# Normalising tiles 1 to 15 of h on GpSimd, and the last self term behind the last main product, in a graph layer on one Trainium2 core

## The chip, the cores and the metric

The kernel runs on one core of a Trainium2 chip. The metric is the device time of one execution in microseconds, the median of several runs. The engines of the core are TensorE (PE in the profile, PEld for its weight loads), VectorE (DVE), ScalarE (ACT), GpSimd (POOL) and SyncE (SP), which here issues the loads. Each engine works through its own queue in order; semaphores tie the queues together.

## The reference

```python
def ref(x, adj, W, b):                      # x 8192x128, adj 8192x8192, W 128x256, all float32
    m = mean(x, -1); v = var(x, -1)
    h = maximum((x - m) / sqrt(v + 1e-5), 0)
    neigh = adj @ h
    return x + h @ W[:, :128].T + neigh @ W[:, 128:].T + b
```

## The kernel before

**Tiling.** h has 64 tiles of 128 rows; the 8192 rows of the result are 16 groups of 512 columns (the result is kept transposed). `adj` arrives as 256 chunks of 128x2048 float32, 1 MB each, in five buffers `raw`. Chunks 0 to 127 (`ORDER`) go through the tiles of h and serve the first eight groups, two chunks per tile up to tile 59 (chunk 2t is the first that needs tile t, so tiles 1, 4, 8 and 12 are first needed by chunks 2, 8, 16 and 24). Chunks 128 to 255 serve the other eight groups, 16 chunks each.

**Products in three passes.** Each float32 operand is split in a high and a low part that TensorE reads in its float32r format. For a chunk ScalarE casts `raw` to `a_hi` (L241), VectorE subtracts, `a_lo = raw - a_hi` (L319, "the split"; it reads two tiles of SBUF), and TensorE makes four matmuls of h_hi with a_hi (L455), four of h_lo with a_hi (L458) and four of h_hi with a_lo (L464, "the third pass"). `a_hi` has three buffers, `a_lo` two. The first two chunks are split in halves (L235, L328).

**Making h.** x comes in batches (`BATCHES`): tiles 0-3, 4-7, 8-11, 12-15, then eight at a time. VectorE takes statistics (`gather`, L333 and L337, some tiles behind each of certain chunks), adds eps, ScalarE takes the root, and VectorE inverts it with a Newton step (`invert`, L350 to L359, the last of which writes `shift` and raises `norm_ready`). The inversions of batches 1, 2 and 3 stand behind the splits of chunks 4, 12 and 19. Then ScalarE's `normalise(k)` works on a part of the tiles (`PARTS`): one activation per tile, Relu(rstd * x + shift) (L249), into the ring `h` of eight tiles, then one cast of the whole part to `h_hi` (L268); VectorE's `normalised_lo(k)` subtracts, h_lo = h - h_hi (L369). A part of one tile is instead normalised twice, to `h_hi` and to `h`. Parts are tiles 0, 1, 2-3, 4-5, 6-7, then four at a time; ScalarE does the part that begins at tile a behind the cast of chunk 2a-2 and VectorE behind the split of chunk 2a-1.

**GpSimd.** Its queue holds nothing up to 337 us but four small fills. Then, for each group, it broadcasts a row of rstd and shift to 128 partitions (`spread`, L221, in the place of tiles of x that are used up) and stores the result of the group (L228).

**The end.** For each group but the last, TensorE makes a self term (w with the group's own h) and a projection (w with the sum) between chunks. For the last group `last_self_term` (six matmuls, L486 to L488, in banks 1 and 2) stands behind chunk 254, ahead of the last chunk. After chunk 255 ScalarE copies the sum from bank 0 in two halves to `h` (L308), TensorE projects each half (L560), VectorE adds bias and x (L447) and SyncE stores (L210).

Of the kernel before, what the change touches and what calls it, by code (L numbers as in the profile page):

```python
# [7 lines left out]
ALU = mybir.AluOpType  # L8
# [7 lines left out]
TILES = N // P  # L16
PER = 4
# [28 lines left out]
BATCHES = [(0, 4), (4, 8), (8, 12), (12, 16)] + [(a, a + 8) for a in range(16, TILES, 8)]  # L46
# [5 lines left out]
INVERT_AT = {i: c + (2 if i < 4 else 1) for i, c in GATHERED.items()}  # L52
X_AT = {3: 1, 6: 2, 12: 3, 18: 4} | {2 * BATCHES[i][0] - 21: i for i in range(5, len(BATCHES))}

PARTS = [(0, 1), (1, 2), (2, 4), (4, 6), (6, 8)] + [(a, a + PER) for a in range(8, TILES, PER)]
AHEAD = 2 * PER

NORMS_AT = 122
# [26 lines left out]
def graph_layer(nc, x, x_t, adj, w_t, bias, norms, out):  # L85
    with ExitStack() as ctx:
# [3 lines left out]
        def sem(name):  # L90
            return ctx.enter_context(nc.semaphore(name))

        base = sb("base", [P, TILES, D])
# [4 lines left out]
        h_hi = sb("h_hi", [P, TILES, D], F32R)  # L98
# [4 lines left out]
        h = sb("h", [P, AHEAD, D])  # L103
# [15 lines left out]
        rstd = sb("rstd", [P, TILES])  # L119
# [20 lines left out]
        newton_step = sem("newton_step")  # L140
        norm_ready = sem("norm_ready")
        h_ready = sem("h_ready")
        h_hi_ready = sem("h_hi_ready")
        h_lo_ready = sem("h_lo_ready")
        w_hi_ready = sem("w_hi_ready")
# [69 lines left out]
        @block.gpsimd  # L215
        def _(pool):
            def spread(q):
                pool.wait_ge(row_loaded[q % 2], 16 * (q // 2 + 1))
                if q:
                    pool.wait_ge(shifted_ready, q)  # L220
                nc.gpsimd.partition_broadcast(rows.rearrange("p n j -> p (n j)"),  # L221
                                              row[:, q % 2, :, :].rearrange("p n j -> p (n j)")).then_inc(rows_ready, 1)

            spread(0)
            for q in range(LAST):
                spread(q + 1)
                pool.wait_ge(out_ready, q + 1)
                pool.dma_start(out[q, :, :], strip_sb[:, q % SLOTS, :]).then_inc(out_stored[q % SLOTS], 16)  # L228

        @block.scalar  # L230
        def _(act):
            def split_half(n):
                half = slice(n % 2 * CHUNK // 2, (n % 2 + 1) * CHUNK // 2)
                act.wait_ge(raw_loaded[n // 2], loads(n // 2))
                nc.scalar.copy(a_hi[:, n // 2, half], raw[:, n // 2, half]).then_inc(hi_ready, 1)  # L235

            def split_hi(c):
                act.wait_ge(raw_loaded[c % RAW], loads(c))
                if c >= HI:
                    act.wait_ge(chunk_used, c - HI + 1)  # L240
                nc.scalar.copy(a_hi[:, c % HI, :], raw[:, c % RAW, :]).then_inc(hi_ready, 1)  # L241

            def root(i):
                a, b = BATCHES[i]
                act.wait_ge(var_ready, i + 1)
                nc.scalar.activation(std[:, a:b], var_eps[:, a:b], ACT.Sqrt).then_inc(std_ready, 1)  # L246

            def normal(place, t):
                return nc.scalar.activation(place, base[:, t, :], ACT.Relu, bias=shift[:, t:t + 1],  # L249
                                            scale=rstd[:, t:t + 1])  # L250

            def normalise(k):
                a, b = PARTS[k]
                place = slice(a % AHEAD, a % AHEAD + b - a)
                i = [n for n, (first, last) in enumerate(BATCHES) if first <= a < last][0]
                act.wait_ge(norm_ready, i + 1)
                if b > AHEAD:

                    act.wait_ge(h_lo_ready, sum(last <= b - AHEAD for _, last in PARTS))
                if b - a == 1:  # L260
                    normal(h_hi[:, a, :], a).then_inc(h_hi_ready, 1)
                    normal(h[:, a, :], a).then_inc(h_ready, 1)
                else:
                    for t in range(a, b):
                        mm = normal(h[:, t % AHEAD, :], t)
                    mm.then_inc(h_ready, 1)
                    act.wait_ge(h_ready, k + 1)
                    nc.scalar.copy(h_hi[:, a:b, :], h[:, place, :]).then_inc(h_hi_ready, 1)  # L268

            def bring_sum(q):  # L270
                act.wait_ge(chunk_used, summed(q))
                if q >= SUMS:
                    act.wait_ge(projected, q - SUMS + 1)
                nc.scalar.copy(n_hi[:, q % SUMS, :], psum[BANK_OF[q]][:]).then_inc(n_hi_ready, 1)

            def own_hi(q):
                act.wait_ge(shifted_ready, q + 1)
                if q:
                    act.wait_ge(projected, q)
                nc.scalar.activation(ht_hi[:], scaled, ACT.Relu).then_inc(ht_hi_ready, 1)  # L280

            root(0)
            split_half(0)
            normalise(0)
            split_half(1)
            split_half(2)
            normalise(1)
            split_half(3)
            for c in range(HALVED, CHUNKS):
                split_hi(c)  # L290
                for i in range(1, len(BATCHES)):
                    if c == INVERT_AT[i]:
                        root(i)
                for k, (a, b) in enumerate(PARTS):
                    if k >= 2 and c == max(2, 2 * a - 2):
                        normalise(k)
                if c == 80:
                    act.wait_ge(consts_loaded, 3 * 16)
                    nc.scalar.copy(w_hi[:], w[:]).then_inc(w_hi_ready, 1)
                for q in range(GROUPS):  # L300
                    if c == extract_at(q) and q < LAST:
                        bring_sum(q)
                    if c == finish_at(q) + 5:
                        own_hi(q)
            act.wait_ge(chunk_used, CHUNKS)
            act.wait_ge(h_lo_ready, len(PARTS))
            for n in range(2):
                nc.scalar.copy(h[:, 2 * n:2 * n + 2, :], psum[BANK_OF[LAST]][:, n * HALF:(n + 1) * HALF]  # L308
                               .rearrange("p (t d) -> p t d", t=2)).then_inc(half_sum_ready, 1)

        @block.vector
        def _(dve):
# [49 lines left out]
            def normalised_lo(k):  # L362
                a, b = PARTS[k]
                place = slice(a % AHEAD, a % AHEAD + b - a)
                dve.wait_ge(h_hi_ready, k + 1)
                if b - a == 1:

                    dve.wait_ge(h_ready, k + 1)
                nc.vector.tensor_tensor(h_lo[:, a:b, :], h[:, place, :], h_hi[:, a:b, :].bitcast(F32),  # L369
                                        ALU.subtract).then_inc(h_lo_ready, 1)  # L370

# [41 lines left out]
            for c in range(1, CHUNKS):  # L413
                if c >= HALVED:
                    split_lo(c)
                if c in GATHER:
                    a, b = GATHER[c]
                    for i in range(1, len(BATCHES)):
                        if a == BATCHES[i][0]:
                            dve.wait_ge(x_loaded[i], 16)  # L420
                    gather(a, b)
                for i in range(1, len(BATCHES)):
                    if c == GATHERED[i]:
                        add_eps(i)
                    if c == INVERT_AT[i]:
                        invert(i)
                for k, (a, b) in enumerate(PARTS):
                    if k >= 2 and c == max(2, 2 * a - 1 - (a == 2)):
                        normalised_lo(k)
                if c == 81:  # L430
                    dve.wait_ge(w_hi_ready, 1)
                    nc.vector.tensor_tensor(w_lo[:], w[:], w_hi[:].bitcast(F32), ALU.subtract).then_inc(w_lo_ready, 1)
                for q in range(GROUPS):
                    if c == finish_at(q) + 8 and q < LAST:
                        add_up(q)
                    if c == extract_at(q) and q < LAST:
                        sum_lo(q)
                    if c == finish_at(q) + 1:
                        scale(q)
                    if c == finish_at(q) + 2:  # L440
                        shift_over(q)
                    if c == finish_at(q) + 5:
                        own_lo(q)
# [8 lines left out]
        def _(pe):  # L452
# [77 lines left out]
            for c in range(HALVED, CHUNKS):  # L530
# [19 lines left out]
                for q in range(GROUPS):  # L550
                    if c == finish_at(q) + 6:
                        if q < LAST:
                            self_term(q)
                            project(q)
                        else:
                            last_self_term()
            for n in range(2):
                half = slice(n * HALF, (n + 1) * HALF)
                pe.wait_ge(half_sum_ready, n + 1)
# [30 lines left out]
```

## Time and profile before

| | us |
|---|---|
| median of three runs | 735.01 (734.35 to 735.67) |
| profiled execution | 734.65 |
| its span, first to last instruction | 732.7 |
| PE busy | 726.3 (99%) |
| DVE busy | 671.1 (92%) |
| ACT busy | 541.5 (74%) |
| POOL busy | 57.5 (8%) |

The span is shorter than the execution by what lies around the first and the last instruction. A busy TensorE is not one at its peak: its matmuls are pipelined, so its pace is read from the starts of successive groups. The granted TensorE clock is 1.00 in the whole span, and the DMA engines are busy all the time until some 20 us before the end.

### The profile page before, as it was taken

How to read it: one execution, taken by the hardware profiler on the slowest of the kernel's cores; microseconds unless marked ns; L12 is line 12 of the kernel's file. 1: busy time of each engine (PE TensorE's matmuls, PEld its weight loads, DVE VectorE, ACT ScalarE, POOL GpSimd, SP SyncE). 2: the span in 40 equal slices, each digit the busy share in tenths (PEclk: the TensorE clock that was granted, in tenths of full speed). 3: DMA queues.
4: the chain of work that ended last, by engine and by line, in shares of the span. 5: the costliest groups of instructions: out<-in, count | busy, mean ns of one | idle time of the engine just before them, and what ended most of it. 6: DMA issues, size and time to landing. Idle time of an engine off the chain costs nothing.

```text
span 732.7 us, 8329 instructions
## 1 busy us (share of the span) xinstructions
PE 726.3 (99%) x3185; PEld 597.9 (82%) x3185; DVE 671.1 (92%) x547; ACT 541.5 (74%) x386; POOL 57.5 (8%) x35
## 2 busy tenths in 40 slices
PE   8999999999999999999999999999999999999998
PEld 6778888888888888888888888888888888888886
DVE  7999999999999999998899998999999999999985
ACT  7788777887778788777777666677666776667663
POOL 0000000000000000001020220112202122021200
PEclk9999999999999999999999999999999999999999
DMA  9999999999999999998999999999999999999991
GB/s 372 418 420 420 404 405 414 376 411 413 368 420 388 407 398 392 379 394 323 422 420 391 402 384 393 382 378 410 371 392 385 381 399 378 386 412 380 370 384 47
DMA packets 42919, 281.82 MB, mean 385 GB/s; under 512 B 5280, under 2 KB 5792, under 8 KB 10112
## 3 DMA queue, kind: packets, MB, share of 16 engines
q1 hardware_dynamic: 41680, 277.37, 95.4%
q0 software_dynamic: 1200, 3.93, 1.3%
q8 instruction: 25, 0.41, 0.2%
q14 instruction: 14, 0.11, 0.0%
HBM read 277.02 MB, written 4.26 MB: 384 GB/s over the span
## 4 chain that ended last, share of the span: by engine, by line
PE 96%; DVE 1%; ACT 1%; DMA 1%; issue 0%; SPq 0%; ACTq 0%
PE bank L464 31%; PE bank L455 31%; PE bank L458 31%; DVE a_lo L319 1%; DMA raw<-adj_in 1%; ACT a_hi L235 1%; PE bank L492 0%; PE bank L475 0%; PE bank L494 0%; PE bank L477 0%; PE bank L493 0%; PE bank L476 0%; ACT a_hi L241 0%; DVE a_lo L328 0%; DVE strip_sb L447 0%
## 5 line engine op out<-in xcount | busy, mean ns | idle before, releaser
L319 DVE TENSOR_TENSOR a_lo<-raw,a_hi 128x2048 fp32r<-128x2048 f32 x254 | 584.2, 2314 | 46.3 <-PE bank L464 30.4
L241 ACT CAST a_hi<-raw 128x2048 fp32r<-128x2048 f32 x254 | 484.8, 1916 | 169.4 <-PE bank L464 132.4
L464 PE MATMUL bank<-a_lo,h_hi 128*128 128x512 f32 x1020 | 273.5, 390 | 0.6 <-DVE a_lo L319 0.6
L455 PE MATMUL bank<-a_hi,h_hi 128*128 128x512 f32 x1016 | 271.6, 389 | 0.0
L458 PE MATMUL bank<-a_hi,h_lo 128*128 128x512 f32 x1016 | 271.6, 389 | 0.0
L464 PEld LDWEIGHTS bank<-a_lo,h_hi 128*128 128x128 f32 x1020 | 190.8, 188 | 42.4 <-DVE a_lo L319 3.3
L458 PEld LDWEIGHTS bank<-a_hi,h_lo 128*128 128x128 f32 x1016 | 190.7, 188 | 39.6
L455 PEld LDWEIGHTS bank<-a_hi,h_hi 128*128 128x128 f32 x1016 | 190.7, 188 | 39.6
L221 POOL PARTITION_BROADCAST base<-base x16 | 48.8, 3052 | 448.5 <-DMA base<-norms 337.4
L249 ACT ACTIVATE h<-base,shift,rstd 128x128 f32<-128x128 f32 x64 | 26.6, 484 | 0.0
L228 POOL DMA_DIRECT2D out<-strip_sb x15 | 8.5, 568 | 199.3 <-DVE strip_sb L400 199.3
L333 DVE BATCH_NORM_STATS2 moments<-base 128x6 f32<-128x128 f32 x64 | 17.1, 285 | 2.2 <-DMA base<-x_in 2.2
L337 DVE BATCH_NORM_AGGREGATE mean_var<-moments 128x2 f32<-128x6 f32 x64 | 10.1, 176 | 1.8
L400 DVE SCALAR_TENSOR_TENSOR strip_sb<-bank,bias_col,strip_sb 128x512 f32<-128x512 f32 x15 | 11.2, 745 | 0.0
L369 DVE TENSOR_TENSOR h_lo<-h,h_hi 128x512 fp32r<-128x512 f32 (+2 forms) x19 | 11.1, 587 | 0.0
L387 DVE TENSOR_TENSOR base<-base 128x512 f32<-128x512 f32 x16 | 11.0, 685 | 0.0
L382 DVE TENSOR_TENSOR base<-strip_sb,base 128x512 f32<-128x512 f32 x16 | 11.0, 685 | 0.0
L393 DVE SCALAR_TENSOR_TENSOR ht_lo<-base,ht_hi 128x512 fp32r<-128x512 f32 x16 | 10.9, 679 | 0.0
L268 ACT CAST h_hi<-h 128x512 fp32r<-128x512 f32 (+1 forms) x17 | 9.9, 584 | 0.5
L374 DVE TENSOR_TENSOR n_lo<-bank,n_hi 128x512 fp32r<-128x512 f32 x15 | 10.3, 685 | 0.0
L280 ACT ACTIVATE ht_hi<-base 128x512 fp32r<-128x512 f32 x16 | 10.0, 626 | 0.0
L246 ACT ACTIVATE std<-var_eps 128x8 f32<-128x8 f32 (+1 forms) x10 | 2.1, 206 | 9.1 <-DVE var_eps L343 9.1
(52 smaller groups left out, 108.8 us busy)
## 6 DMA issues: line engine op xcount, KB each, us to landing
raw<-adj_in SPq DMA_DIRECT2D x256, 1024.0 KB, 7.4
strip_sb<-x_t_in SPq DMA_DIRECT2D x16, 256.0 KB, 7.1
out<-strip_sb POOLq DMA_DIRECT2D x15, 256.0 KB, 6.7
base<-x_in SPq DMA_DIRECT2D x6, 512.0 KB, 8.7
base<-x_in SPq DMA_DIRECT2D x4, 256.0 KB, 9.3
base<-norms SPq DMA_DIRECT2D x16, 4.0 KB
out<-strip_sb SPq DMA_DIRECT2D x2, 128.0 KB, 1.8
w<-w_t_in SPq DMA_DIRECT2D x2, 64.0 KB, 6.1
```

The source lines that it names most:

```text
L221: nc.gpsimd.partition_broadcast(rows.rearrange("p n j -> p (n j)"), row[:, q % 2, :, :].rearrange("p n j -> p (n j)")).then_inc(rows_ready, 1)
L241: nc.scalar.copy(a_hi[:, c % HI, :], raw[:, c % RAW, :]).then_inc(hi_ready, 1)
L249: return nc.scalar.activation(place, base[:, t, :], ACT.Relu, bias=shift[:, t:t + 1], scale=rstd[:, t:t + 1])
L319: nc.vector.tensor_tensor(a_lo[:, c % LO, :], raw[:, c % RAW, :], a_hi[:, c % HI, :].bitcast(F32), ALU.subtract).then_inc(lo_ready, 1)
L333: stats = nc.vector.bn_stats(moments[:, t, :], base[:, t, :])
L369: nc.vector.tensor_tensor(h_lo[:, a:b, :], h[:, place, :], h_hi[:, a:b, :].bitcast(F32), ALU.subtract).then_inc(h_lo_ready, 1)
L382: nc.vector.tensor_tensor(scaled, strip_sb[:, q % SLOTS, :], rows[:, 0, :], ALU.mult).then_inc(scaled_ready, 1)
L387: nc.vector.tensor_tensor(scaled, scaled, rows[:, 1, :], ALU.add).then_inc(shifted_ready, 1)
L400: nc.vector.scalar_tensor_tensor(out=slot, in0=work[:], scalar=bias_col[:], in1=slot, op0=ALU.add, op1=ALU.add).then_inc(out_ready, 1)
L455: nc.tensor.matmul(bank[:], h_hi[:, tile, :], a_hi[:, c % HI, n * BANK:(n + 1) * BANK], start=first, stop=False)
L458: nc.tensor.matmul(bank[:], h_lo[:, tile, :], a_hi[:, c % HI, n * BANK:(n + 1) * BANK], start=False, stop=False)
L464: mm = nc.tensor.matmul(bank[:], h_hi[:, tile, :], a_lo[:, c % LO, n * BANK:(n + 1) * BANK], start=False, stop=last)
```

## The change

The parts of h become tiles 0, 1-3, and then four at a time. For parts 1 to 4 (`BY_POOL = 5`, tiles 1 to 15) GpSimd scales and shifts each tile into the ring `h` (one tensor_scalar per tile), waits for its own semaphore, and takes the maximum with zero over the whole part in one instruction. ScalarE waits for it at the place where it normalised before, and only casts to `h_hi`. Tile 0 stays as it was, and so do parts 5 and up, but for numbers of semaphores. VectorE's `normalised_lo` for tiles 2-3 and 6-7 disappears as a step of its own. `last_self_term` moves from behind chunk 254 to behind chunk 255.

```diff
-PARTS = [(0, 1), (1, 2), (2, 4), (4, 6), (6, 8)] + [(a, a + PER) for a in range(8, TILES, PER)]
+PARTS = [(0, 1), (1, 4)] + [(a, a + PER) for a in range(4, TILES, PER)]
+BY_POOL = 5
...
         def _(pool):
...
+            def normalise(k):
+                a, b = PARTS[k]
+                place = slice(a % AHEAD, a % AHEAD + b - a)
+                i = [n for n, (first, last) in enumerate(BATCHES) if first <= a < last][0]
+                pool.wait_ge(norm_ready, i + 1)
+                if b > AHEAD:
+                    pool.wait_ge(h_lo_ready, sum(last <= b - AHEAD for _, last in PARTS))
+                for t in range(a, b):
+                    mm = nc.gpsimd.tensor_scalar(h[:, t % AHEAD, :], base[:, t, :], rstd[:, t:t + 1], shift[:, t:t + 1],
+                                                 ALU.mult, ALU.add)
+                mm.then_inc(pool_scaled, 1)
+                pool.wait_ge(pool_scaled, k)
+                nc.gpsimd.tensor_scalar(h[:, place, :], h[:, place, :], 0.0, None, ALU.max).then_inc(pool_ready, 1)
+
+            for k in range(1, BY_POOL):
+                normalise(k)
             spread(0)
...
         def _(act):
...
+            def normalise_first():
+                act.wait_ge(norm_ready, 1)
+                normal(h_hi[:, 0, :], 0).then_inc(h_hi_ready, 1)
+                normal(h[:, 0, :], 0).then_inc(h_ready, 1)
+
             def normalise(k):
...
-                act.wait_ge(norm_ready, i + 1)
-                if b > AHEAD:
+                if k < BY_POOL:
+                    act.wait_ge(pool_ready, k)
+                else:
+                    i = [n for n, (first, last) in enumerate(BATCHES) if first <= a < last][0]
+                    act.wait_ge(norm_ready, i + 1)
                     act.wait_ge(h_lo_ready, sum(last <= b - AHEAD for _, last in PARTS))
-                if b - a == 1:
-                    normal(h_hi[:, a, :], a).then_inc(h_hi_ready, 1)
-                    normal(h[:, a, :], a).then_inc(h_ready, 1)
-                else:
                     for t in range(a, b):
                         mm = normal(h[:, t % AHEAD, :], t)
                     mm.then_inc(h_ready, 1)
-                    act.wait_ge(h_ready, k + 1)
-                    nc.scalar.copy(h_hi[:, a:b, :], h[:, place, :]).then_inc(h_hi_ready, 1)
+                    act.wait_ge(h_ready, k - BY_POOL + 2)
+                nc.scalar.copy(h_hi[:, a:b, :], h[:, place, :]).then_inc(h_hi_ready, 1)
...
-                    if k >= 2 and c == max(2, 2 * a - 2):
+                    if k >= 2 and c == 2 * a - 2:
                         normalise(k)
...
         def _(pe):
...
                         if q < LAST:
                             self_term(q)
                             project(q)
-                        else:
-                            last_self_term()
+
+            last_self_term()
             for n in range(2):
```

## Rows read from the trace of the kernel before

**Rows 1.** The page: busy time by engine, and the costliest group of VectorE.

```profile
PE 726.3 (99%) x3185; PEld 597.9 (82%) x3185; DVE 671.1 (92%) x547; ACT 541.5 (74%) x386; POOL 57.5 (8%) x35
...
L319 DVE TENSOR_TENSOR a_lo<-raw,a_hi 128x2048 fp32r<-128x2048 f32 x254 | 584.2, 2314 | 46.3 <-PE bank L464 30.4
```

**Rows 2.** Timeline of TensorE (start, duration, instructions): third passes of chunks 7, 14, 15, 22, 23.

```profile
30.06 1.07 PE L464 MATMUL bank<-a_lo,h_hi 128*128 128x512 f32 x4
...
49.51 1.07 PE L464 MATMUL bank<-a_lo,h_hi 128*128 128x512 f32 x4
...
52.57 1.19 PE L464 MATMUL bank<-a_lo,h_hi 128*128 128x512 f32 x4 [0.15 <-DVE a_lo L319]
...
71.85 1.07 PE L464 MATMUL bank<-a_lo,h_hi 128*128 128x512 f32 x4
...
74.57 1.07 PE L464 MATMUL bank<-a_lo,h_hi 128*128 128x512 f32 x4
```

**Rows 3.** Waits, 0 to 60 us: in total, times, longest (us).

```profile
PEld bank L464 <- DVE a_lo L319: 2.6, 7, 0.8
```

**Rows 4.** Timeline of VectorE and ScalarE around the normalisation of tiles 4 and 5.

```profile
21.91 0.16 DVE L359 SCALAR_TENSOR_TENSOR shift<-mean_var,rstd 128x4 f32<-128x4 f32 x1
21.99 4.58 DVE L319 TENSOR_TENSOR a_lo<-raw,a_hi 128x2048 fp32r<-128x2048 f32 x2
22.32 1.92 ACT L241 CAST a_hi<-raw 128x2048 fp32r<-128x2048 f32 x1 [1.24 <-DMA raw<-adj_in]
...
24.14 0.87 ACT L249 ACTIVATE h<-base,shift,rstd 128x128 f32<-128x128 f32 x2
...
27.30 2.29 DVE L319 TENSOR_TENSOR a_lo<-raw,a_hi 128x2048 fp32r<-128x2048 f32 x1
```

**Rows 5.** Timeline of the same engines, tiles 8-11, and the inversion for tiles 12-15.

```profile
44.31 4.49 DVE L319 TENSOR_TENSOR a_lo<-raw,a_hi 128x2048 fp32r<-128x2048 f32 x2
...
46.08 1.65 ACT L249 ACTIVATE h<-base,shift,rstd 128x128 f32<-128x128 f32 x4
...
50.23 2.29 DVE L319 TENSOR_TENSOR a_lo<-raw,a_hi 128x2048 fp32r<-128x2048 f32 x1 [0.74 <-ACT a_hi L241]
...
63.52 0.16 DVE L359 SCALAR_TENSOR_TENSOR shift<-mean_var,rstd 128x4 f32<-128x4 f32 x1
```

**Rows 6.** Groups by line and form (busy us, mean ns): a GpSimd fill, ScalarE's cast.

```profile
L268 ACT CAST h_hi<-h 128x512 fp32r<-128x512 f32 x14 | 8.7, 622 | 0.4
...
L583 POOL MEMSET const-float32-0.0<- 128x1 f32 x1 | 0.1, 93 | 0.2 <-issue 0.2
```

**Rows 7.** GpSimd's broadcasts (ns, least, median, most), and two with VectorE beside them.

```profile
L221 POOL PARTITION_BROADCAST base<-base x16: 1296/3186/3367, 337.8 to 688.6; - x16
...
365.86 5.46 DVE L319 TENSOR_TENSOR a_lo<-raw,a_hi 128x2048 fp32r<-128x2048 f32 x2
...
366.11 3.20 POOL L221 PARTITION_BROADCAST base<-base  x1 [25.53 <-DVE base L387]
...
387.81 0.69 DVE L374 TENSOR_TENSOR n_lo<-bank,n_hi 128x512 fp32r<-128x512 f32 x1
...
388.07 1.30 POOL L221 PARTITION_BROADCAST base<-base  x1 [5.67 <-DVE base L387]
```

**Rows 8.** Timeline of VectorE at the start: rstd and shift, the first half split.

```profile
6.13 0.16 DVE L359 SCALAR_TENSOR_TENSOR shift<-mean_var,rstd 128x4 f32<-128x4 f32 x1
...
7.08 1.23 DVE L328 TENSOR_TENSOR a_lo<-raw,a_hi 128x1024 fp32r<-128x1024 f32 x1 [0.79 <-ACT a_hi L235]
```

**Rows 9.** Timeline of the end: self term, last chunk, ScalarE's copies, final matmuls.

```profile
724.64 0.28 PE L486 MATMUL bank<-ht_hi,w_hi 128*128 128x256 f32 x1
...
725.36 1.09 PE L455 MATMUL bank<-a_hi,h_hi 128*128 128x512 f32 x4
...
728.30 0.65 ACT L308 COPY h<-bank 128x256 f32<-128x256 f32 x2 [6.93 <-PE bank L464]
728.73 1.13 PE L560 MATMUL bank<-h,w 128*128 128x256 f32 x4 [0.46 <-ACT h L308]
```

More of the change, by code:

```diff
@@ L142, in graph_layer @@
         h_ready = sem("h_ready")
+        pool_scaled = sem("pool_scaled")
+        pool_ready = sem("pool_ready")
         h_hi_ready = sem("h_hi_ready")
@@ L254, in normalise @@
                 place = slice(a % AHEAD, a % AHEAD + b - a)
-                i = [n for n, (first, last) in enumerate(BATCHES) if first <= a < last][0]
-                act.wait_ge(norm_ready, i + 1)
-                if b > AHEAD:
+                if k < BY_POOL:
[3 more added lines that the diff above has]
+                    act.wait_ge(norm_ready, i + 1)
                     act.wait_ge(h_lo_ready, sum(last <= b - AHEAD for _, last in PARTS))
-                if b - a == 1:
-                    normal(h_hi[:, a, :], a).then_inc(h_hi_ready, 1)
-                    normal(h[:, a, :], a).then_inc(h_ready, 1)
-                else:
                     for t in range(a, b):
@@ L283, in _ @@
             split_half(0)
-            normalise(0)
+            normalise_first()
             split_half(1)
@@ L365, in normalised_lo @@
                 dve.wait_ge(h_hi_ready, k + 1)
-                if b - a == 1:
-                    dve.wait_ge(h_ready, k + 1)
+                if k == 0:
+                    dve.wait_ge(h_ready, 1)
                 nc.vector.tensor_tensor(h_lo[:, a:b, :], h[:, place, :], h_hi[:, a:b, :].bitcast(F32),
@@ L427, in _ @@
                 for k, (a, b) in enumerate(PARTS):
-                    if k >= 2 and c == max(2, 2 * a - 1 - (a == 2)):
+                    if k >= 2 and c == 2 * a - 1:
                         normalised_lo(k)
```

## The prediction

> **What bounds the kernel now.** I read the page first: busy shares and the costliest groups. TensorE is busy for 99% of the span, and the largest helper is VectorE's split of a chunk, 2.31 us for each of 254 chunks [rows 1]. Then the timeline of TensorE in the steady stretch: the third pass of one chunk to that of the next is 74.57 - 71.85 = 2.72 us [rows 2]. So any time saved on ScalarE or VectorE is worth something only where TensorE falls behind this spacing. Between chunks 7 and 14 it does so by 49.51 - 30.06 - 7 x 2.72 = 0.41 us, from 14 to 15 by 0.34 us and from 15 to 22 by 52.57 to 71.85 less 7 x 2.72 = 0.24 us [rows 2]. The waits of the first 60 us say that what ends last there is the split: the weight load of the third pass waits for it seven times, 2.6 us in all, 0.8 us at most [rows 3]. The stretch that the change touches can therefore give back little, and it has the split as its narrow place. The margin of the split is small: for chunk 7 it ends at 27.30 + 2.29 = 29.59 us, 0.47 us ahead of its use at 30.06 [rows 2, 4].
>
> **What ScalarE loses.** For tiles 4 and 5 ScalarE spends 0.87 us on two normalisations ahead of its copy [rows 4], for tiles 8 to 11 1.65 us on four [rows 5]. The latter is the step that makes chunk 15 late: its cast starts behind normalisations and copy, and VectorE waits 0.74 us for it until 50.23 [rows 5]. Removing them is worth at most the 0.34 us of chunk 15 and a part of the 0.41 and 0.24 us beside it.
>
> **What it puts in their place.** GpSimd now does one scale-and-shift per tile and, behind a wait on its own semaphore, one maximum per part. ScalarE waits for that maximum at the place where it normalised, and only then casts the next chunk. Queued behind the waiting ScalarE instruction are the copy to h_hi and the cast of the next chunk; VectorE's split of that chunk waits for the cast, TensorE for both. So the result of the change hangs on how soon GpSimd delivers.
>
> **Price of GpSimd's operations.** No row shows either. From below: a fill of one column is 0.09 us [rows 6]. From above: the broadcast to 128x1024 takes 1.30 us where nothing holds it [rows 7]. Scaled by columns, the broadcast gives 0.16 us for 128 and 0.65 us for 512; ScalarE takes 1.65 / 4 = 0.41 us for 128 [rows 5]. I take 0.30 us for a scale-and-shift (between 0.16 and 0.41) and 0.65 us for the maximum of four tiles, with 0.09 to 1.30 us as ends. The Trainium skill, "GPSIMD Engine Reference", section 3.1, has 0.77 us as a good case for 512 elements; with it each of the three large parts would come 0.12 us later.
>
> **Sharing with VectorE.** This is the step that decides. The sixteen broadcasts last 1.30 us at least, 3.19 us in the median [rows 7]. The short one at 388.07 began while VectorE read PSUM and one SBUF tile [rows 7]. The one at 366.11 began 0.25 us into a VectorE subtraction of two SBUF tiles (365.86, normally 2.29 us, so until 368.15), and ended at 369.31, that is 1.2 us after that subtraction: it stood still until the subtraction was over. And the pair of subtractions took 5.46 us [rows 7] where pairs take 4.49 us [rows 5]: the second one then stood for 0.97 us behind the broadcast. So the two exclude each other for a whole instruction, and a waiting GpSimd instruction gets in at the next boundary, ahead of the next subtraction. I assume the same for a scale-and-shift and a maximum, which read SBUF as well. The Trainium skill states it as a rule ("SBUF — State Buffer", section "Who interferes with whom"): a VectorE instruction with two SBUF inputs and a GpSimd instruction that reads SBUF block each other fully, whichever starts first. By that rule, which speaks against this change, the forecast below holds; without it the second rival does. The rows show it for the broadcast alone.
>
> **Tiles 4 to 7.** rstd and shift are there at 21.91 + 0.16 = 22.07; VectorE's split of chunk 5 has begun at 21.99, and chunk 6's follows directly, 4.58 us for both [rows 4]. GpSimd waits until 24.28, does its first tile until 24.58; the split of chunk 6 takes 24.58 to 26.87. Three more tiles go into VectorE's statistics (one SBUF input) and its idle time behind them: 27.77. The maximum ends at about 28.45. That four tiles might slip in together at 24.28 changes nothing: the maximum waits for the semaphore, and the split of chunk 6 is queued by then. ScalarE's copy (0.62 us [rows 6]) overlaps its neighbours by a tenth: 29.0; cast of chunk 7 (1.92 us): 30.95; split (2.29 us): 33.25. TensorE wanted it at 30.06: +3.2 us.
>
> **Tiles 8 to 11.** The split of chunk 13 starts at 44.31, at the end of the preceding inversion [rows 5]. The same chain: first tile 46.55 to 46.85, split of chunk 14 until 49.1, three tiles until 50.0, maximum 50.7, copy 51.3, cast of chunk 15 53.2, its split 55.5. TensorE began that pass at 52.57: +2.9 us.
>
> **Tiles 12 to 15.** These are asked for three chunks after their rstd (63.52 + 0.16 = 63.68 [rows 5]) rather than two. The split of chunk 20 ends at 65.85; two or three tiles go beside the statistics, and the last one before or behind the split of chunk 21. The maximum ends at 69.65 or, with one split more, 72.25; copy, cast and split (0.55 + 1.9 + 2.25 us) bring chunk 23 to 74.4 or 77.0, against 74.57 [rows 2]: 0 to +2.4, I take +1.2 us.
>
> **Tiles 1 to 3.** rstd is there at 6.13 + 0.16 = 6.29 us, so GpSimd can start 0.8 us before VectorE's first half split at 7.08 [rows 8]. About two tiles go in before it; the third and the maximum compete with half splits and with the small h_lo of tile 0, for which TensorE waits. ScalarE saves two pairs of normalisations and is ready sooner. -0.3 to +0.9 us; I take +0.2 us.
>
> **The last self term.** Its six matmuls start from 724.64 on and the next pass stands at 725.36, 0.72 us later [rows 9]. Behind the last main product they run while ScalarE copies the first half (728.30, two copies in 0.65 us), in the wait of TensorE until 728.73 [rows 9], 0.46 us of idle time. The main product ends 0.72 us sooner, the copies too, and the final matmuls follow either the self term or the copies: -0.4 to -0.7, I take -0.5 us. Their two banks, 1 and 2, are not the one that ScalarE reads. What the self term needs (ht_lo, the preceding output) is long there, so no wait takes the place.
>
> **Sum.** +0.2 + 3.2 + 2.9 + 1.2 - 0.5 us. TensorE being late, the small waits between (0.41 and 0.24 us) vanish: -0.65. Together +6.35 us. After 75 us nothing gives it back, as TensorE has no wait of size there. The profiled execution took 734.65 us (span 732.7 and 1.95 around it); the median of the runs, 735.01, is 0.36 above. Forecast 734.65 + 6.35 = 741.0 us. With GpSimd at 0.16 and 0.35 us each of the three parts comes some 0.9 us sooner: about 738.5. With 0.41 and 1.30 us each comes 1.1 us later, and the last surely: about 745.5.
>
> **Rivals.** First: GpSimd gets a whole part through at one boundary, so that only the split in progress holds it. Tiles 4 to 7 are then ready at 24.28 + 1.2 + 0.65 + 0.1 = 26.2; split of chunk 6 until 28.5, statistics 0.7, split of chunk 7 until 31.5: +1.45. Tiles 8 to 11 likewise until 53.8: +1.25. The last part +0.2, the first 0. With -0.65 and -0.5: +1.75, 736.4 us. For it: the boundary is won by the one who waits. Against it: the maximum waits for a semaphore, with VectorE queued.
>
> Second, faster: ordinary GpSimd arithmetic is not held by VectorE. Tiles 4 to 7 are ready at 22.1 + 4 x 0.30 + 0.1 + 0.65 = 24.05, where ScalarE asks at 24.14 [rows 4]; it decides whether this chain fits in the 2 us between rstd and the request. Then 0.41 + 0.34 + 0.24 and some 0.25 us at the start are gained, and 0.5 at the end: -1.75, 732.9 us. Against it: the rows on the broadcast.
>
> Third, slower still: TensorE now stands for up to 2.7 us at a time, which no row shows; if the granted clock fell from 2.4 GHz, or GpSimd's operations cost more than taken, 746 us and more.
>
> **How the numbers follow.** Forecast 0.62, first rival 0.13, second 0.18, third 0.07. About 0.2% (1.5 us) can be told from no change. The second rival lies around that bound: 0.10 faster, 0.08 same; 0.05 of the first is same: slower 0.77. Range: the forecast's own 738.5 to 745.5; to leave out no more than 2 in 10 it must reach the second rival: 733.0 to 745.5.
>
> **What would show it.** Right: GpSimd's first tile of a part lasts some 2 us and the rest 0.3; ScalarE's waits for GpSimd are some 4 us for the second and third part; TensorE has idle stretches near 28 and 53 us; the pass of chunk 23 starts near 81 us; the self term stands behind the last main product. Wrong: GpSimd's instructions are short while a split runs, or ScalarE hardly waits for them.

## The result, and the profile after

The changed kernel takes 749.88 us (median of four runs, 749.74 to 750.09) against 735.18 for the one before: ratio 1.0201, 95% interval 1.0184 to 1.0219. It is slower, as forecast, but by 14.7 us instead of 6.35; the time lies outside the stated range of 733.0 to 745.5. The profiled execution has a span of 748.2 us, 15.5 above that of before, and the differences below are taken between the two spans.

The page after, busy time by engine and VectorE's costliest group, which answer to [rows 1] (the split is now L342, the passes of TensorE L478, L481 and L487):

```profile
PE 731.0 (98%) x3185; PEld 601.5 (80%) x3185; DVE 671.8 (90%) x545; ACT 535.2 (72%) x369; POOL 85.2 (11%) x54
...
L342 DVE TENSOR_TENSOR a_lo<-raw,a_hi 128x2048 fp32r<-128x2048 f32 x254 | 584.6, 2314 | 58.3 <-PE bank L487 32.5
```

The splits are as long as they were. What is new stands in the waits (us in total, times, longest), from 0 to 100 us, where [rows 3] had the split as the only narrow place:

```profile
ACT h_hi L291 <- POOL h L240: 22.6, 4, 6.5
DVE a_lo L342 <- ACT a_hi L261: 13.5, 3, 4.8
...
PEld bank L478 <- ACT a_hi L261: 9.0, 3, 3.3
POOL h L236 <- issue: 8.7, 1, 8.7
PE bank L478 <- ACT a_hi L261: 7.7, 3, 2.9
...
PE bank L546 <- ACT a_hi L255: 3.5, 1, 3.5
```

ScalarE waits for GpSimd's maximum four times, 22.6 us in all; behind it VectorE waits for the next cast, and TensorE for the same. GpSimd's timeline shows why (start, duration; L236 are the scale-and-shifts of a part, L240 its maximum):

```profile
9.17 3.40 POOL L236 TENSOR_SCALAR h<-base,rstd,shift 128x128 f32<-128x128 f32 x3 [8.73 <-issue]
12.65 1.21 POOL L240 TENSOR_SCALAR h<-h 128x384 f32<-128x384 f32 x1
25.75 5.83 POOL L236 TENSOR_SCALAR h<-base,rstd,shift 128x128 f32<-128x128 f32 x4 [11.89 <-DVE shift L382]
31.67 1.49 POOL L240 TENSOR_SCALAR h<-h 128x512 f32<-128x512 f32 x1
51.81 5.76 POOL L236 TENSOR_SCALAR h<-base,rstd,shift 128x128 f32<-128x128 f32 x4 [18.65 <-DVE shift L382]
57.66 1.49 POOL L240 TENSOR_SCALAR h<-h 128x512 f32<-128x512 f32 x1
75.19 7.88 POOL L236 TENSOR_SCALAR h<-base,rstd,shift 128x128 f32<-128x128 f32 x4 [16.05 <-DVE shift L382]
83.16 1.49 POOL L240 TENSOR_SCALAR h<-h 128x512 f32<-128x512 f32 x1
```

And TensorE's timeline where it answers to [rows 2]: third passes of chunks 2, 6, 8, 16, 22, 23 and 24, and the four long waits (2.86 us is the one ahead of chunk 23):

```profile
15.40 0.73 PE L546 MATMUL bank<-a_hi,h_hi 128*128 128x512 f32 x2 [3.53 <-ACT a_hi L255]
...
21.21 1.07 PE L487 MATMUL bank<-a_lo,h_hi 128*128 128x512 f32 x4
...
32.09 1.07 PE L487 MATMUL bank<-a_lo,h_hi 128*128 128x512 f32 x4
35.66 1.39 PE L478 MATMUL bank<-a_hi,h_hi 128*128 128x512 f32 x4 [2.50 <-ACT a_hi L261]
...
41.92 1.07 PE L487 MATMUL bank<-a_lo,h_hi 128*128 128x512 f32 x4
...
61.65 1.20 PE L478 MATMUL bank<-a_hi,h_hi 128*128 128x512 f32 x4 [2.34 <-ACT a_hi L261]
...
66.87 1.09 PE L487 MATMUL bank<-a_lo,h_hi 128*128 128x512 f32 x4
...
83.22 1.07 PE L487 MATMUL bank<-a_lo,h_hi 128*128 128x512 f32 x4
87.15 1.63 PE L478 MATMUL bank<-a_hi,h_hi 128*128 128x512 f32 x4 [2.86 <-ACT a_hi L261]
...
90.28 1.47 PE L487 MATMUL bank<-a_lo,h_hi 128*128 128x512 f32 x4
...
93.43 1.07 PE L487 MATMUL bank<-a_lo,h_hi 128*128 128x512 f32 x4
```

Before, chunk 22 was at 71.85 and chunk 23 at 74.57 [rows 2], and chunks 2, 6, 8, 16 and 24 here:

```profile
15.72 1.10 PE L464 MATMUL bank<-a_lo,h_hi 128*128 128x512 f32 x4
...
27.34 1.07 PE L464 MATMUL bank<-a_lo,h_hi 128*128 128x512 f32 x4
...
32.78 1.07 PE L464 MATMUL bank<-a_lo,h_hi 128*128 128x512 f32 x4
...
55.42 1.15 PE L464 MATMUL bank<-a_lo,h_hi 128*128 128x512 f32 x4
...
77.29 1.07 PE L464 MATMUL bank<-a_lo,h_hi 128*128 128x512 f32 x4
```

So the lateness is 4.75 us at chunk 6 (tiles 1 to 3), 9.14 at chunk 8 (tiles 4 to 7 add 4.39), 11.45 at chunk 16 (tiles 8 to 11 add 2.31 net of the small waits that vanish), 11.37 at chunk 22 and 16.14 at chunk 24 (tiles 12 to 15 add 4.77). The end gives back some 0.7, which leaves 15.4 of the 15.5.

The end itself, answering to [rows 9]: the self term (L509 to L511) now stands behind the last third pass, and the final matmuls (L583) follow it with no wait.

```profile
742.70 1.07 PE L487 MATMUL bank<-a_lo,h_hi 128*128 128x512 f32 x4
743.61 0.28 PE L509 MATMUL bank<-ht_hi,w_hi 128*128 128x256 f32 x1
...
743.81 0.65 ACT L331 COPY h<-bank 128x256 f32<-128x256 f32 x2 [6.19 <-PE bank L487]
...
744.33 1.04 PE L583 MATMUL bank<-h,w 128*128 128x256 f32 x4
```

### The profile page after: what moved, and what is told of

Same layout as the page of the kernel before. It is cut to its first block, busy times and chain, and to the rows that moved or that the text cites. A ratio compares the mean times of both kernels' runs of the same rounds, so it can differ in the third digit from the quotient of the medians.

```text
span 748.2 us, 8328 instructions
## 1 busy us (share of the span) xinstructions
PE 731.0 (98%) x3185; PEld 601.5 (80%) x3185; DVE 671.8 (90%) x545; ACT 535.2 (72%) x369; POOL 85.2 (11%) x54
## 4 chain that ended last, share of the span: by engine, by line
PE 90%; DVE 4%; POOL 3%; issue 2%; ACT 1%; DMA 0%; ACTq 0%; DVEq 0%; POOLq 0%
PE bank L487 29%; PE bank L481 29%; PE bank L478 29%; DVE a_lo L342 2%; POOL h L236 2%; ACT a_hi L261 1%; POOL h L240 1%; PE bank L515 0%; PE bank L498 0%; PE bank L516 0%; PE bank L499 0%; PE bank L517 0%; PE bank L500 0%; DMA base<-x_in 0%; DVE moments L356 0%
## 5 line engine op out<-in xcount | busy, mean ns | idle before, releaser
L342 DVE TENSOR_TENSOR a_lo<-raw,a_hi 128x2048 fp32r<-128x2048 f32 x254 | 584.6, 2314 | 58.3 <-PE bank L487 32.5
L478 PE MATMUL bank<-a_hi,h_hi 128*128 128x512 f32 x1016 | 272.7, 390 | 7.7 <-ACT a_hi L261 7.7
L487 PE MATMUL bank<-a_lo,h_hi 128*128 128x512 f32 x1020 | 274.9, 392 | 0.3 <-DVE a_lo L342 0.2
L481 PE MATMUL bank<-a_hi,h_lo 128*128 128x512 f32 x1016 | 273.3, 391 | 0.0
L478 PEld LDWEIGHTS bank<-a_hi,h_hi 128*128 128x128 f32 x1016 | 190.9, 188 | 48.7 <-ACT a_hi L261 9.0
L487 PEld LDWEIGHTS bank<-a_lo,h_hi 128*128 128x128 f32 x1020 | 192.7, 189 | 41.8 <-DVE a_lo L342 1.5
L481 PEld LDWEIGHTS bank<-a_hi,h_lo 128*128 128x128 f32 x1016 | 191.8, 189 | 40.0
L236 POOL TENSOR_SCALAR h<-base,rstd,shift 128x128 f32<-128x128 f32 x15 | 22.9, 1537 | 55.3 <-DVE shift L382 46.6
L291 ACT CAST h_hi<-h 128x512 fp32r<-128x512 f32 (+1 forms) x16 | 9.8, 614 | 23.0 <-POOL h L240 22.6
L269 ACT ACTIVATE h<-base,shift,rstd 128x128 f32<-128x128 f32 x49 | 20.3, 483 | 0.0
```

Of the source, the lines that this page charges most:

```text
L236: mm = nc.gpsimd.tensor_scalar(h[:, t % AHEAD, :], base[:, t, :], rstd[:, t:t + 1], shift[:, t:t + 1], ALU.mult, ALU.add)
L342: nc.vector.tensor_tensor(a_lo[:, c % LO, :], raw[:, c % RAW, :], a_hi[:, c % HI, :].bitcast(F32), ALU.subtract).then_inc(lo_ready, 1)
L478: nc.tensor.matmul(bank[:], h_hi[:, tile, :], a_hi[:, c % HI, n * BANK:(n + 1) * BANK], start=first, stop=False)
L481: nc.tensor.matmul(bank[:], h_lo[:, tile, :], a_hi[:, c % HI, n * BANK:(n + 1) * BANK], start=False, stop=False)
L487: mm = nc.tensor.matmul(bank[:], h_hi[:, tile, :], a_lo[:, c % LO, n * BANK:(n + 1) * BANK], start=False, stop=last)
```

## The experiments

In all of them "before" is the kernel before on the same chip: 734.88 to 735.03 us. All but the last two kernels ran once, and 21 runs of the kernel before lie between 734.15 and 735.57 us; so differences of a few tenths of a microsecond are read from the traces, not from the times. `...` marks what is left out of a diff.

**GpSimd against splits with one input.** The question that decides: do two-input splits hold GpSimd up?

```diff
+ONE_INPUT = (5, 6, 13, 14, 20, 21, 22)
...
+                if c in ONE_INPUT:
+                    for n in range(4):
+                        mm = nc.vector.bn_stats(junk[:, 4 * ONE_INPUT.index(c) + n, :], raw[:, c % RAW, n * BANK:(n + 1) * BANK])
+                    mm.then_inc(lo_ready, 1)
+                    return
                 nc.vector.tensor_tensor(a_lo[:, c % LO, :], raw[:, c % RAW, :], a_hi[:, c % HI, :].bitcast(F32),
...
```

> VectorE's splits of chunks 5, 6, 13, 14, 20, 21 and 22, those that run while GpSimd works on the three parts of four tiles, are left out and four bn_stats over the same 2048 columns stand in their place: the same length within some tenths, but one SBUF input instead of two (the low parts of these chunks are then old data). Theory (two-input splits and GpSimd exclude each other): every scale-and-shift lasts 0.45 us from the first on, a part is ready 4 x 0.43 + 0.1 + 1.49 = 3.3 us after its rstd instead of 7.5 to 9.7, ScalarE waits some 1 to 2 us instead of 6.2, TensorE stands for under 1 us at chunks 7, 15 and 23, and the time falls by 9 to 11 us to about 740. Rival (GpSimd's first instruction after a long idle time is slow by itself): first tiles of 2.4 to 4.6 us as in the changed kernel, 748 to 750 us.

Measured: 739.43 us, 10.4 us below the changed kernel. GpSimd's timeline for the second part:

```profile
25.85 1.74 POOL L238 TENSOR_SCALAR h<-base,rstd,shift 128x128 f32<-128x128 f32 x4 [11.91 <-DVE shift L389]
27.67 1.49 POOL L242 TENSOR_SCALAR h<-h 128x512 f32<-128x512 f32 x1
```

Four tiles take 1.74 us instead of 5.83; the other two parts of four are alike, and TensorE has no long wait at chunks 7, 15 and 23 any more. The exclusion with the splits is shown, for plain GpSimd arithmetic as for the broadcast. A bn_stats also writes far less than a split; that the second input counts and not the writing is not separated by this run. It is read from [rows 7]: beside a VectorE subtraction with one SBUF input, which writes SBUF, the broadcast at 388.07 kept its shortest time, 1.30 us. What is left, 4.4 us above before, is mostly the first part: chunk 6 is 32.20 - 27.34 = 4.86 us late, of which 3.87 are left at chunk 24. Some 1.8 us more come in behind chunk 30, which no run explains, and the end gives back 0.7 (4.9 in all by the spans, 737.6 and 732.7).

**Who gets in between two splits.** The individual tiles in the changed kernel were not alike: the first of the second part waited out two splits, the first of the third part only one.

```profile
25.75 4.53 POOL L236 TENSOR_SCALAR h<-base,rstd,shift 128x128 f32<-128x128 f32 x1 [11.89 <-DVE shift L382]
...
51.81 2.44 POOL L236 TENSOR_SCALAR h<-base,rstd,shift 128x128 f32<-128x128 f32 x1 [18.65 <-DVE shift L382]
```

```diff
                 if c >= HALVED:
+                    if c in (6, 22):
+                        nc.vector.bn_stats(junk[:], base[:, 0, :])
                     split_lo(c)
```

> VectorE does one bn_stats of 128 columns into a scratch tile (one SBUF input, 0.28 us) ahead of the splits of chunks 6 and 22; the rest is as in the changed kernel. There the first tile of the second part waited out two splits (4.53 us), the third tile of the fourth part too (4.60 us), while the first tile of the third part got in after one (2.44 us). Theory: a split that is already free to go follows the one before without a gap, and GpSimd gets in only where VectorE pauses or runs an instruction with one SBUF input; then both long tiles shrink to 2.3 to 2.6 us. The part as a whole gains little, since the next tiles stand before the next split: 749 to 750.5 us in all. Rival (GpSimd always loses to a queued split, or its first instruction is long by itself): 4.5 and 4.6 us as before.

Measured: 749.27 us. Timeline of GpSimd, first and second tile of the second part:

```profile
25.47 2.43 POOL L237 TENSOR_SCALAR h<-base,rstd,shift 128x128 f32<-128x128 f32 x1 [11.89 <-DVE shift L383]
...
27.89 2.48 POOL L237 TENSOR_SCALAR h<-base,rstd,shift 128x128 f32<-128x128 f32 x1
```

4.53 became 2.43, and in the fourth part 4.60 became 2.48. With a one-input instruction of 0.29 us between two splits GpSimd gets in at once; without it the tile waits out both. The other traces agree: in the parts of four, a tile took 4.53 to 4.60 us wherever the second split followed the first without a pause, and 2.42 to 2.44 us where that split had itself waited 0.06 to 0.29 us for TensorE or ScalarE. The second tile then stands before the next split, so the part gains almost nothing, as expected.

That holds for these tiles and not for every GpSimd instruction. The broadcast of [rows 7] that began at 366.11 got in between two splits though the second was free to go: its cast was over at 365.76 + 1.91 = 367.67, it began at 368.06 without a pause, and it then lasted 3.25 us. Why the two differ no run shows.

```profile
365.76 1.91 ACT L241 CAST a_hi<-raw 128x2048 fp32r<-128x2048 f32 x1 [0.57 <-DMA raw<-adj_in]
...
368.06 3.25 DVE L319 TENSOR_TENSOR a_lo<-raw,a_hi 128x2048 fp32r<-128x2048 f32 x1
```

**Why GpSimd starts at 9.17 us.** rstd of the first tiles is there at 6.02 us in the changed kernel, and no wait on another engine is shown ("issue").

```diff
+            nc.gpsimd.memset(junk[:, 0, :], 0.0).then_inc(junk_ready, 1)
+            pool.wait_ge(junk_ready, 1)
+            nc.gpsimd.tensor_scalar(junk[:, 1, :], junk[:, 0, :], junk[:, 0, 0:1], junk[:, 0, 1:2],
+                                    ALU.mult, ALU.add).then_inc(junk_ready, 1)
             for k in range(1, BY_POOL):
                 normalise(k)
```

> GpSimd begins with a memset and one scale-and-shift of a 128x128 scratch tile, with no wait for another engine. Theory A (GpSimd can't do its first arithmetic before some 9 us after the start, whatever it is): the scratch instruction too starts at about 9 us, the first real tile not sooner than in the changed kernel, 749 to 751 us. Theory B (it is a price of the first use, paid from the moment that the first instruction is given): the scratch instruction takes it, the first real tile starts at 6.2 us when its rstd is there, the first part is ready by 9 to 10 us instead of 13.9 and the time falls to 745 to 746 us.

Measured: 751.62 us. GpSimd's timeline:

```profile
0.72 0.20 POOL L244 MEMSET junk<- 128x128 f32 x1 [0.29 <-POOLq L612]
10.80 1.01 POOL L246 TENSOR_SCALAR junk<-junk 128x128 f32<-128x128 f32 x1 [9.87 <-issue]
11.80 1.30 POOL L238 TENSOR_SCALAR h<-base,rstd,shift 128x128 f32<-128x128 f32 x3
```

Even a scratch instruction that waits for nobody starts only at 10.80, and the real tiles behind it: as theory A has it, with a start later by some 1.6 us than expected. Against theory B the run says less than it seems to, since a price that is paid from 0.8 us on and lasts past 9 us would look the same. Between the memset and the scratch instruction lie two configuration instructions. The trace of the changed kernel has such a pair too, and a second one between its last maximum and its first broadcast:

```profile
L236 POOLq MODIFY_POOL_CONFIG  x2: 11/11/11, 0.8 to 0.8; - x2
...
L224 POOLq MODIFY_POOL_CONFIG  x2: 12/12/12, 84.8 to 84.9; - x2
```

The next run takes away what might need them.

```diff
-                nc.gpsimd.partition_broadcast(rows.rearrange("p n j -> p (n j)"),
-                                              row[:, q % 2, :, :].rearrange("p n j -> p (n j)")).then_inc(rows_ready, 1)
+                nc.gpsimd.memset(rows.rearrange("p n j -> p (n j)"), 0.0).then_inc(rows_ready, 1)
```

> The sixteen broadcasts of rstd and shift, the only GpSimd instructions that are no plain arithmetic, become memsets to zero (left out by that: the group's own h, so the self terms are zero); all else as in the changed kernel. Theory (GpSimd is held at the start by the loading that its two configuration instructions at 0.8 us begin, and these belong to the broadcast): they disappear, the first tile starts at 6.1 us, right behind its rstd, instead of 9.2; two tiles are done before the first half split at 7.4, the first part is ready by 9 to 11 us instead of 13.9, and the time falls by 2 to 4 us to 746 to 748. Rival (the start at 9.2 belongs to plain arithmetic or to VectorE's splits): no tile before 9 us, within 1 us of 749.9.

Measured: 747.67 us. GpSimd's timeline:

```profile
6.36 1.30 POOL L235 TENSOR_SCALAR h<-base,rstd,shift 128x128 f32<-128x128 f32 x3 [5.91 <-DVE shift L381]
7.75 2.02 POOL L239 TENSOR_SCALAR h<-h 128x384 f32<-128x384 f32 x1
```

The first tile starts right behind its rstd and the part is done at 9.77 instead of 13.86. One expectation failed: the first pair of configuration instructions is still there, at 0.7 and 0.8 us; only the second pair is gone. So the first pair alone does not hold GpSimd up past 6.36 us, when rstd is there; the hold until 9 us goes with a program that has broadcasts beside the arithmetic. It would fit that such a program changes GpSimd's configuration twice in every execution, so that the arithmetic meets a fresh one at the start; no run tests that, and what is loaded in that time no run shows. With the hold gone, the third pass of chunk 2 begins at 16.26, 0.54 us late, and that of chunk 6 at 27.47, 0.13 us late: near the +0.2 us of the prediction.

The time fell by only 2.2 us, though chunk 6 gained 4.6. The runs with parts alone bear on that.

**Parts alone.** A list of the parts that GpSimd does replaces `BY_POOL`; the other parts go back to ScalarE's activations.

```diff
-BY_POOL = 5
+ON_POOL = [2, 3, 4]      # [1], [3] and [] in the other runs
...
-                if k < BY_POOL:
-                    act.wait_ge(pool_ready, k)
+                if k in ON_POOL:
+                    act.wait_ge(pool_ready, ON_POOL.index(k) + 1)
```

> Tiles 1 to 3 are normalised by ScalarE again (still as one part), GpSimd does only the three parts of four tiles. Theory: each part costs by itself, and the first one costs the 4.7 us by which chunk 6 is late in the changed kernel; then the time falls from 749.9 to about 745, and chunk 6's third pass starts near 27.3 us as before the change. Rival: the losses are not additive, a TensorE that is on time at chunk 6 meets the second part earlier and loses there what it gained; then 748 to 750 us.

Measured: 747.43 us, between the two expectations. Chunk 6's third pass begins at 28.38: 1.04 us late, since three activations and a copy on ScalarE now stand in one block ahead of the last half cast. And chunk 7's begins at 35.85, 7.47 us behind it, where the changed kernel has 6.47 (32.09 to 38.56). The losses are not additive.

> The changed kernel with all parts on ScalarE again: what remains is the new grouping (tiles 1 to 3 and 4 to 7 as one part each) and the moved self term. Theory: the grouping delays chunk 6 by some 1.0 us (as in the run with three parts on GpSimd: 28.4 instead of 27.3) and chunk 7 by some 0.5 more, of which the later small waits take back part; with 0.74 us less at the end 735 to 736 us. Rival (the grouping is free): 734.2 us.

Measured: 733.96 us. The rival was nearly right: the grouping costs 0.84 us at chunk 6 (28.18), but by chunk 22 all but 0.04 is taken back (71.89 against 71.85), because the small waits vanish.

> Only tiles 8 to 11 on GpSimd, the other parts on ScalarE. In the changed kernel this part cost 3.0 us beyond the spacing of 2.72, with rstd 9.25 us ahead of the third pass that needs it (TensorE was late already). Theory (losses are not additive: a TensorE that is on time leaves VectorE less lead, 7.8 us as before the change): the same 7.4 us of GpSimd cost 4 to 4.5 us here, and the time is 3.5 to 4.2 us above that with no part on GpSimd. Rival (additive): 2.7 us above it.

Measured: 739.33 us, 5.4 above the run with none. From chunk 14's third pass to chunk 15's it is 57.06 - 50.62 = 6.44 us, 3.72 beyond the spacing, against 63.98 - 58.24 - 2.72 = 3.02 in the changed kernel: more, in the direction expected, yet short of 4 to 4.5. The time rose by more than either expectation: 0.5 us of the 5.4 are there at chunk 1 already (14.65 against 14.11 in the run with none), and some 0.7 us are lost behind chunk 23, where VectorE lets TensorE wait.

> Only tiles 1 to 3 on GpSimd. Theory: GpSimd starts at 9.2 us as in the changed kernel, chunk 6 is 4.7 us later than before, and the small waits at chunks 7 to 22 (0.41, 0.34 and 0.24 us) vanish because TensorE is late: 735.0 + 4.7 - 1.0 - 0.7 = 738.0 us. Rival (nothing is taken back): 739 us.

Measured: 738.59 us, between the expectations. Chunk 6's third pass begins at 32.94 (5.60 late), chunk 22's at 76.46 (4.61 late): exactly the 0.99 us of small waits was taken back, but the start was worse than in the changed kernel.

**TensorE's clock.** Behind the waits of 3.53, 2.50 and 2.86 us the passes of the changed kernel are slow: behind the first, the third pass of chunk 1 took 1.70 us from its start to the next pass (17.63 to 19.33) instead of 0.91, and the granted clock is 0.5 there, which is the lower of the two levels, 1.2 instead of 2.4 GHz. Behind the wait of 2.34 us they are not. The windows by ten microseconds (length, busy times of the engines, granted clock, DMA share, GB/s):

```profile
10.00:20.00 10.00, 6.47 (x22) 4.86 (x21) 6.55 (x12) 5.44 (x6) 3.77 (x4) 0.83 1.02 410
...
30.00:40.00 10.00, 7.50 (x26) 5.71 (x26) 5.13 (x8) 6.03 (x4) 3.07 (x5) 0.83 0.78 279
```

```diff
                 if n == 2:
+                    pe.wait_ge(zeros_ready, 2)
+                    feed(15, psum[4])                               # ahead of the second half of chunk 1
                     pe.wait_ge(hi_ready, 4)
...
+                if c in (7, 15, 23):
+                    feed({7: 10, 15: 9, 23: 11}[c], terms[0][1])    # matmuls of zeros, added to the open bank
                 pe.wait_ge(hi_ready, count(c))
```

> Matmuls of a tile of zeros, added to a bank that is open at that place, stand in TensorE's queue ahead of its long waits: 15 ahead of the second half of chunk 1, 10, 9 and 11 ahead of chunks 7, 15 and 23. They take 0.23 us each and end before the wait does. Theory (TensorE's clock falls behind such a wait and this costs 1.7, 1.2 and 1.2 us at the first, second and fourth part): all matmuls behind the waits have the usual 0.23 us spacing, the granted clock stays at 1.0, and the time falls by 3.5 to 4.5 us to about 746. Rival (the next split ends last in any case, the slow matmuls lie beside it): within 1 us of 749.9.

Measured: 748.74 us, granted clock 1.0 in every such window. All slow passes are gone, yet only 1.1 us is won, near the rival. Chunk 2 was 1.47 us sooner (19.74), chunk 8 0.91 (41.01), chunk 16 0.24 (66.63), chunk 24 1.27 (92.16): what the clock gives back at one part, the next wait for GpSimd takes, since that runs from VectorE's inversion and not from TensorE (GpSimd begins the second part at 25.87 us here and at 25.75 in the changed kernel).

**Both causes out.** The edits of the first and the fourth run together.

> The two causes taken out together: memsets in place of the sixteen broadcasts (so no configuration instructions at the start; the self terms are zero by that), and four bn_stats in place of the splits of chunks 5, 6, 13, 14, 20, 21 and 22 (their low parts are old data). Theory (these two are the whole loss, the clock included): first part at 6.4 us, every part of four ready 3.3 us after its rstd, no long wait of TensorE, granted clock 1.0 throughout: 733.5 to 735 us. Rival (a third cause, the length of GpSimd's own instructions or the clock): 737 us or more.

Measured: 733.94 us; no wait of TensorE is above 1.6 us, and the mean granted clock is 0.999. That is the time of the moved self term alone (734.10 below). The hold at the start and the exclusion with the splits are the whole loss; the clock falls as their consequence. The two configuration instructions at the start are there again, against what was expected. And the run with no part on GpSimd took 733.96 us: even unhindered, GpSimd's work gains nothing here.

**The moved self term, and a better version.** The diff is the last hunk of the change, on the kernel before.

> The kernel before with the last self term moved behind the last main product, nothing else. Theory: -0.5 us (-0.4 to -0.7), 734.5 us, and the final matmuls follow the self term without a wait for ScalarE. Rival (the matmuls of the self term push the final ones back by their own length): within 0.1 us of before.

Measured: 734.10 us against 734.88, ratio 0.9993 (0.9985 to 1.0002): the times don't tell it from no change. The trace resolves it: from chunk 254's third pass to the issue of the last store it is 729.98 - 723.74 = 6.24 us before and 729.30 - 723.80 = 5.50 us here, 0.74 us less. These are the final matmuls of this run, without the wait of [rows 9]:

```profile
728.02 0.28 PE L488 MATMUL bank<-ht_lo,w_hi 128*128 128x256 f32 x1
728.14 1.04 PE L560 MATMUL bank<-h,w 128*128 128x256 f32 x4
```

```diff
-PARTS = [(0, 1), (1, 2), (2, 4), (4, 6), (6, 8)] + [(a, a + PER) for a in range(8, TILES, PER)]
+PARTS = [(0, 1), (1, 2)] + [(a, a + 2) for a in range(2, 12, 2)] + [(a, a + PER) for a in range(12, TILES, PER)]
```

> The kernel before with the last self term moved, and tiles 8 to 11 normalised by ScalarE as two parts of two instead of one of four, with no work on GpSimd. Theory: ScalarE's block of 2.27 us behind the cast of chunk 14 shrinks to 1.3, chunk 15 is on time, and the 0.34 us that TensorE lost there, with the 0.1 us each at chunks 16 and 17, come on top of the end: -0.9 us, 734.1 us. Rival (VectorE's additional small subtraction takes it back): -0.5 us, as the end alone.

Measured: 734.48 us, ratio 0.9993 (0.9984 to 1.0002), nothing beyond the end. Chunk 15 is on time (49.81 to 52.53, 2.72 us), as meant, but from chunk 19 to 20 it is now 66.44 - 63.41 = 3.03 us: the block of ScalarE that was moved behind the cast of chunk 18 meets a chunk that lands late (ScalarE waits 1.83 us for it there). The wait moved. No version that was run is shown to be faster than the kernel before.

## Why the prediction missed, step by step

By the traces the terms of the sum came out as 4.75, 4.39, 2.31 (net of the small waits), 4.77 and -0.7: 15.5 us, where the sum has 6.35. Of the 9.1 us between them 4.6 belong to tiles 1 to 3, 3.6 to tiles 12 to 15 and 1.2 to tiles 4 to 7.

- **What bounds the kernel: right.** The small waits of 0.41, 0.34 and 0.24 us were all there was to gain; in the run with tiles 1 to 3 alone 0.99 us vanished.
- **Sharing with VectorE: right in substance, wrong in one clause.** The exclusion, read from the broadcasts, decides the sign (10.4 us less with one-input instructions in place of splits: four tiles take 1.74 us instead of 5.83). This agrees with the rule of the Trainium skill in "SBUF — State Buffer", section "Who interferes with whom". The clause "a waiting GpSimd instruction gets in at the next boundary, ahead of the next subtraction" was read rightly from the broadcast of [rows 7] and failed where it was carried over to plain arithmetic: a split that is free to go follows directly, and tiles lasted 4.53 and 4.60 us, two splits long.
- **Price of GpSimd's operations: missed.** Alone, a tile takes 0.45 us (taken: 0.30) and the maximum of four 1.49 us (taken: 0.65; its upper end, 1.30, was too low as well). Broadcast columns were no measure for arithmetic. The maximum alone makes each part 0.84 us later. The Trainium skill's 0.77 us for 512 elements, its best case ("GPSIMD Engine Reference", section 3.1), is half of what this form takes here; the measurement decides.
- **Tiles 1 to 3, "I take +0.2 us": the largest miss.** Measured +4.75 us at chunk 6. The step let GpSimd start 0.8 us before VectorE's first half split; it started at 9.17 us. Without broadcasts in the program the step holds: +0.13 us at chunk 6. From the configuration at 0.84 us to the first tile at 9.17 it is 8.3 us. The Trainium skill's "GPSIMD Engine Reference", section 2.1, has the first call to a freshly loaded kernel pay about 6 us behind the configuration, with no instruction shown for it; whether that is what holds GpSimd here no run shows. Two half splits then made the first tile 2.52 us long, and the part was ready at 13.86. That such a hold could meet the first part belonged among the rivals.
- **Tiles 4 to 7, +3.2 us:** measured +4.39 at chunk 8. GpSimd was ready 7.5 us behind rstd, not 6.4. That its part of the loss did not grow as much is due to TensorE, which was late already: rstd was there 9.2 us ahead of the pass, not 8.0. The slow clock is in this number too.
- **Tiles 8 to 11, +2.9 us:** the wait cost 63.98 - 58.24 - (52.57 - 49.51) = 2.68. Right in size, but by two errors: GpSimd 1.1 us slower, and TensorE late. With TensorE less late, in the run with this part alone, it is 3.38 by the same sum.
- **Tiles 12 to 15, +1.2 us (0 to 2.4):** measured +4.77. GpSimd was ready 9.56 us behind rstd, where the longer of the two forecast cases has 8.6: three splits stood in its way, and the maximum was long. The chain also had the end wrong: not the split of chunk 23 came last (over at 87.13 + 2.29 = 89.42) but TensorE's own first two passes, which took 90.28 - 87.15 = 3.13 us at the lower clock instead of 1.82.
- **Third rival, the clock or dearer operations, 746 us and more:** both conditions came true, though at 0.07 it was given little. The clock is worth 1.1 us net. But the hold at the start, the largest miss, is not in this rival either, so that its time came true is in part luck.
- **The last self term, -0.5 us:** right in mechanism; 0.74 in the trace. The final matmuls start 0.65 us sooner, counted from chunk 254's third pass (4.34 us behind it instead of 4.99), and lose the short pause between them (1.13 to 1.04 us for the four).
- **"After 75 us nothing gives it back": right** for the changed kernel, whose lateness of 16.14 us at chunk 24 arrives at the end less the 0.7 of the tail.

## What to carry to other kernels

A plain GpSimd instruction that reads SBUF beside a VectorE that subtracts two SBUF tiles without pause can be as long as the splits in front of it, whatever it does itself. Here work moved there is cheap only where VectorE pauses or reads one tile, or where nobody asks for the result for several of its instructions. And cheap is not yet a gain: with both hindrances out the time was that of the kernel with no part on GpSimd (733.94 and 733.96 us). Take GpSimd's prices from the same operation, not from another by its columns, and look for what holds the engine at the start of the program. And when several stalls of one chain are added up, the lateness from the first is slack for the second: sum them along the chain, not side by side.

## What was not expected of the hardware

- A plain GpSimd arithmetic instruction started no sooner than 8.95 to 10.8 us in the runs whose program has a broadcast and that gave GpSimd work from the start; in the two runs with memsets in the broadcasts' place it started at 6.36 and 6.57 us, behind its rstd. What sets the start in the former is open.
- The maximum over 128x384 takes 1.21 us and over 128x512 1.49 us on GpSimd, with VectorE idle: 0.28 us more for 128 more columns.
- Of two queued splits the second follows the first without letting a plain GpSimd tile in; one one-input instruction of 0.29 us between them, or a wait of 0.06 us of the second split, suffices for it to get in. A broadcast got in without either.
